# Patch-stage attention with v as the stationary operand in column tiles, denominators by ones, masked k copies on ScalarE, and one rotary addition

**Profile.** One profiled execution on the slowest core, in us unless ns is written; L12 is line 12 of the kernel. 1 busy time (PEld: TensorE's weight loads), 2 busy tenths in 40 slices (PEclk: granted clock), 3 DMA queues, 4 the chain that ended last, 5 costly groups with the idle time before them and its releaser, 6 DMA issues. The chain is left out here.

```text
span 1221.2 us, 28747 instructions
## 1 busy us (share of the span) xinstructions
PE 1092.7 (89%) x8047; PEld 776.4 (64%) x8047; DVE 997.0 (82%) x3190; ACT 681.1 (56%) x1706; POOL 327.2 (27%) x1026
## 2 busy tenths in 40 slices
PE   6999999999789999920499999999999999899998
PEld 4788878888654444400388655555555555799997
DVE  4899999999747769989643699999999998777774
ACT  1444343444334359989343378787877777444442
POOL 0124434334100000000000344344444443433330
PEclk9999999999879999965699999999999999799999
DMA  5111111110000014666200010000000000000000
GB/s 206 52 41 40 39 39 39 39 41 23 2 0 1 0 40 175 207 195 209 65 1 0 1 44 0 0 0 1 2 2 0 0 0 1 6 28 26 26 26 31
DMA packets 23721, 50.19 MB, mean 41 GB/s; under 512 B 3536, under 2 KB 8688, under 8 KB 23664
## 3 DMA queue, kind: packets, MB, share of 16 engines
q1 hardware_dynamic: 23520, 48.72, 12.1%
q10 hardware_dynamic: 144, 0.79, 0.2%
HBM read 32.72 MB, written 16.78 MB: 41 GB/s over the span
## 5 line engine op out<-in xcount | busy, mean ns | idle before, releaser
L1894 PE MATMUL down_out<-ffn_down,x_all 128*128 128x256 f32 x312 | 72.2, 393 | 71.3 <-ACT x_all L1878 71.1
L1894 PEld LDWEIGHTS down_out<-ffn_down,x_all 128*128 128x128 f32 x312 | 60.2, 197 | 83.5 <-ACT x_all L1878 72.8
L340 PE MATMUL patch_hy<-patch_w_patch,patch_patches 128*128 128x256 f32 x384 | 97.8, 408 | 7.8 <-DMA patch_patches<-in_patches 7.1
L1157 PE MATMUL layer_pj<-ffn_gate,layer_xT 128*128 128x384 f32 x256 | 99.7, 512 | 1.4 <-ACT layer_xT L1233 1.4
L473 ACT ACTIVATE patch_probs<-patch_probs 128x512 f32<-128x512 f32 x64 | 40.3, 630 | 96.3 <-DVE patch_probs L598 96.3
L340 PEld LDWEIGHTS patch_hy<-patch_w_patch,patch_patches 128*128 128x128 f32 x384 | 75.0, 202 | 23.3 <-DMA patch_w_patch<-in_w_patch 7.1
L1545 PE MATMUL wide_prod<-x_all,ffn_gate 128*128 (+1 forms) x192 | 85.4, 601 | 0.7 <-ACT x_all L1578 0.7
L1545 PE MATMUL wide_prod<-x_all,ffn_up 128*128 (+1 forms) x192 | 82.6, 592 | 0.0
L1239 ACT ACTIVATE layer_probs<-layer_sc 128x512 f32<-128x512 f32 x128 | 69.5, 595 | 1.9 <-PE layer_sc L1179 0.4
L448 ACT COPY patch_v_diag<-patch_v_rows 64x32 f32<-64x32 f32 x128 | 27.9, 218 | 69.0 <-PE patch_ao L379 62.2
L1545 PEld LDWEIGHTS wide_prod<-x_all,ffn_up 128*128 128x128 f32 x192 | 36.5, 190 | 45.9 <-issue 44.5
(11 more groups left out here) (269 smaller groups left out, 2982.5 us busy)
## 6 DMA issues: line engine op xcount, KB each, us to landing
patch_patches<-in_patches SPq DMA_DIRECT2D x32, 384.0 KB, 3.0
up_rows_dram<-wide_magic_x SPq DMA_DIRECT2D x48, 256.0 KB, 2.0
x_all<-up_rows_dram SPq DMA_DIRECT2D x24, 512.0 KB, 4.5
out<-experts_result SPq DMA_DIRECT2D x32, 128.0 KB, 1.7
patch_w_patch<-in_w_patch ACTq DMA_DIRECT2D x1, 768.0 KB, 6.1
patch_ffn_raw<-in_ffn_gate SPq DMA_DIRECT2D x1, 768.0 KB, 6.7
patch_ffn_raw<-in_ffn_up SPq DMA_DIRECT2D x1, 768.0 KB, 8.1
patch_ffn_raw<-in_ffn_down SPq DMA_DIRECT2D x1, 768.0 KB, 9.4
```

Source lines behind the costliest of these rows:

```text
L340: mm = pe.matmul(hy[:, 0:D], patches[:, s, c], w_patch[:, c], start=c == 0, stop=c == PC - 1)
L1157: mm = pe.matmul(pj[:, 0:QKV], xT[:, s, c], w_qkv[late][:, c], start=c == 0, stop=c == KC - 1)
L1894: mm = pe.matmul(out[:, s, 0:D], whole[:, s, c], w_down[:, c], start=c == 0, stop=c == FC - 1)
```

**Old kernel.**

| | PE | DVE | ACT | POOL |
|---|---|---|---|---|
| busy in the whole span, us | 1092.7 | 997.0 | 681.1 | 327.2 |
| busy in 200 to 250 us (patch stage), us of 50 | 48.16 | 46.77 | 20.86 | 20.46 |

**Reference program.**

```python
def _L0_attn_ref(x, Wq, Wk, Wv, Wo):      # H = 16 heads, G = 4 heads for each k and v head, hd = 16
    q, k, v = x @ Wq, x @ Wk, x @ Wv
    ...
    q, k = _rope(q, ...), _rope(k, ...)   # pairs (x0*cos - x1*sin, x0*sin + x1*cos)
    ...
    scores = jnp.einsum('bhqd,bhkd->bhqk', q, k) / jnp.sqrt(jnp.float32(D))
    p = jax.nn.softmax(scores, axis=-1)
    o = jnp.einsum('bhqk,bhkd->bhqd', p, v)
    o = o.transpose(0, 2, 1, 3).reshape(B, S, D)
    return o @ Wo
```

**Patch.**

- In the patch stage, v (spread over the two key halves) becomes the stationary operand, 32 columns wide, and the turned probabilities move. Four such products stand in four column tiles of the array. Four more products with ones give every denominator, already spread over the rows that need it. The result comes out turned, so `transpose_attn` and ScalarE's `keep_aT` go.
- The division becomes Ln and Exp on ScalarE (`invert`), and three VectorE operations of 256 columns: a Newton step with its sign turned, and the product that writes `aT`. `residual` subtracts instead of adding.
- The masked copies of k (`spread_k`) move from VectorE, two of 64 x 256, to ScalarE, four of 64 x 128 with the mask as the scale.
- The two rotary additions of 160 columns become one of 320, in the patch stage and in the layer stage.
- The order of the steps changes: PE turns x ahead of the embedding, and q and k right behind it; VectorE softens ahead of the division; ScalarE inverts behind `spread_v`, and copies qT and k ahead of `keep_probsT`.

```diff
--- before.py
+++ after.py
@@ -233,10 +233,11 @@
         qT = sb("qT", [P, 2, 2, 2, SEQ])
         k_diag = sb("k_diag", [P, 2, 2, 2, SEQ])
         v_rows = sb("v_rows", [P, 2, GROUPS * HD])
-        v_diag = sb("v_diag", [P, 2, 2, 2, 2, HD + 1])
+        v_diag = sb("v_diag", [P, 2, 2, 2, 2 * HD])
+        ones = sb("ones", [P, 2 * HD])
         probs = sb("probs", [P, 2, 4, 2 * P])
-        rden = sb("rden", [P, 16])
-        attn = sb("attn", [P, 2, 2, P])
+        log_den, near_inv, close = sb("log_den", [P, 2 * P]), sb("near_inv", [P, 2 * P]), sb("close", [P, 2 * P])
+        minus_inv = sb("minus_inv", [P, 2 * P])
         aT = sb("aT", [P, 2, 2, 2, SEQ])
         probsT = sb("probsT", [P, 2, 4, 2 * P])
         top = sb("top", [P, 2, 2, 8])
@@ -274,8 +275,8 @@
         qkt_done, qt_ready, kd_ready = sem("qkt_done"), sem("qt_ready"), sem("kd_ready")
         v_ready = sem("v_ready")
         scores_done, exp_done = sem("scores_done"), sem("exp_done")
-        pv_done, norm_steps = sem("pv_done"), sem("norm_steps")
-        at_done, at_ready, y_done, out_steps = sem("at_done"), sem("at_ready"), sem("y_done"), sem("out_steps")
+        pv_done, inv_steps, norm_steps = sem("pv_done"), sem("inv_steps"), sem("norm_steps")
+        at_ready, y_done, out_steps = sem("at_ready"), sem("y_done"), sem("out_steps")
 
 
         FRONT = 3
@@ -373,18 +374,13 @@
                 wait_for(pe, pt_ready, 2 * (n + 1))
                 wait_for(pe, v_ready, SPREAD_V * (n + 1))
                 wait_for(pe, at_ready, n)
-                for pair in range(8):
-                    img, t = pair // 4, pair % 4
-                    at = pair * 2 * (HD + 1)
-                    mm = pe.matmul(ao[:, at:at + 2 * (HD + 1)], probsT[:, s, t, img * P:(img + 1) * P],
-                                   v_diag[:, s, img, t % 2].rearrange("p g d -> p (g d)"), start=True, stop=True)
+                for img in range(2):
+                    for t in range(4):
+                        cols = slice(img * P, (img + 1) * P)
+                        pe.matmul(ao[32 * t:32 * t + 32, cols], v_diag[:, s, img, t % 2], probsT[:, s, t, cols], start=True, stop=True)
+                for t in range(4):
+                    mm = pe.matmul(ao[32 * t:32 * t + 32, 2 * P:4 * P], ones[:, :], probsT[:, s, t], start=True, stop=True)
                 mm.then_inc(pv_done, 1)
-
-            def transpose_attn(n, s):
-                wait_for(pe, norm_steps, 2 * (n + 1))
-                for img in range(2):
-                    mm = pe.transpose(ao[:, img * P:(img + 1) * P], attn[:, s, img], identity[:, :])
-                mm.then_inc(at_done, 1)
 
             def output(n, s):
                 wait_for(pe, at_ready, n + 1)
@@ -407,20 +403,18 @@
             def step(t, i, s, has, late):
                 if has(3):
                     scores(t - 3, 1 - s)
+                if has(1):
+                    transpose_x(t - 1, 1 - s)
                 if has(0):
                     embed(t, s, i)
-                if has(1):
-                    transpose_x(t - 1, 1 - s)
-                if has(4):
-                    transpose_attn(t - 4, s)
+                if has(2):
+                    transpose_qk(t - 2, s)
                 if has(3):
                     transpose_probs(t - 3, 1 - s, 0)
                 if has(1):
                     project(t - 1, 1 - s)
                 if has(3):
                     transpose_probs(t - 3, 1 - s, 1)
-                if has(2):
-                    transpose_qk(t - 2, s)
                 if has(4):
                     output(t - 4, s)
                 if has(3):
@@ -446,7 +440,7 @@
                 for img in range(2):
                     for par in range(2):
                         nc.scalar.copy(
-                            v_diag[par * SEQ:(par + 1) * SEQ, s, img, :, par, 0:HD],
+                            v_diag[par * SEQ:(par + 1) * SEQ, s, img, :, par * HD:(par + 1) * HD],
                             v_rows[img * SEQ:(img + 1) * SEQ, s, par * 32:par * 32 + 32].rearrange("p (j d) -> p j d", j=2),
                         ).then_inc(v_ready, 1)
 
@@ -456,11 +450,16 @@
                 nc.scalar.copy(qT[:, s].rearrange("p g a q -> p a g q"),
                                xq[:, 0:2 * TILE].rearrange("p (a g q) -> p a g q", a=2, g=2)).then_inc(qt_ready, 1)
 
-            def keep_aT(n, s):
-                wait_for(act, at_done, n + 1)
-                wait_for(act, y_done, n - 1)
-                nc.scalar.copy(aT[:, s].rearrange("p a g q -> p g a q"),
-                               ao[:, 0:2 * P].rearrange("p (g a q) -> p g a q", g=2, a=2)).then_inc(at_ready, 1)
+            def spread_k(n, s):
+
+                half = GROUPS * HD
+                wait_for(act, scores_done, 2 * (n - 1))
+                for rl in range(2):
+                    for par in range(2):
+                        ins = nc.scalar.activation(k_diag[rl * half:(rl + 1) * half, s, :, par],
+                                                   xq[0:half, 2 * P:3 * P].rearrange("p (g k) -> p g k", g=2),
+                                                   ACT.Copy, scale=k_mask[0:half, par:par + 1])
+                ins.then_inc(kd_ready, 1)
 
             def keep_probsT(n, s, rl):
                 wait_for(act, pt_done, 2 * n + rl + 1)
@@ -472,6 +471,13 @@
                 wait_for(act, soft_steps, 4 * n + 2 * rl + 2)
                 nc.scalar.activation(part, part, ACT.Exp, scale=scale).then_inc(exp_done, 1)
 
+            def invert(n, s):
+                wait_for(act, pv_done, n + 1)
+                nc.scalar.activation(log_den[:], ao[:, 2 * P:4 * P], ACT.Ln).then_inc(inv_steps, 1)
+                wait_for(act, inv_steps, 2 * n + 1)
+                wait_for(act, norm_steps, after(n, 2 * (n - 1) + 2))
+                nc.scalar.activation(near_inv[:], log_den[:], ACT.Exp, scale=-1.0).then_inc(inv_steps, 1)
+
             def beside(t):
 
                 if isinstance(t, int) and t >= TILES + 2:
@@ -480,19 +486,19 @@
             def step(t, i, s, has, late):
                 if has(2):
                     spread_v(t - 2, s)
-                if has(3):
-                    exponent(t - 3, 1 - s, 0)
+                if has(4):
+                    invert(t - 4, s)
                 if has(1):
                     keep_xT(t - 1, 1 - s)
                 if has(3):
+                    exponent(t - 3, 1 - s, 0)
                     exponent(t - 3, 1 - s, 1)
-                if has(4):
-                    keep_aT(t - 4, s)
+                if has(2):
+                    keep_qT(t - 2, s)
+                    spread_k(t - 2, s)
                 if has(3):
                     keep_probsT(t - 3, 1 - s, 0)
                     keep_probsT(t - 3, 1 - s, 1)
-                if has(2):
-                    keep_qT(t - 2, s)
                 beside(t)
 
             over(act, step, (TILES,), DEPTH, PEEL, 4)
@@ -538,10 +544,11 @@
             nc.vector.memset(magic[:], MAGIC)
             nc.vector.memset(v_diag[:], 0.0).then_inc(consts_ready, 1)
             dve.wait_ge(consts_ready, 1)
+            nc.vector.memset(ones[:], 0.0).then_inc(consts_ready, 1)
+            nc.vector.memset(spare[:], 0.0).then_inc(consts_ready, 1)
+            dve.wait_ge(consts_ready, 3)
             for par in range(2):
-                part = slice(par * SEQ, (par + 1) * SEQ)
-                for s in range(2):
-                    nc.vector.memset(v_diag[part, s, :, :, par, HD:HD + 1].rearrange("p a b c -> p (a b c)"), 1.0).then_inc(consts_ready, 1)
+                nc.vector.memset(ones[par * SEQ:(par + 1) * SEQ, par * HD:(par + 1) * HD], 1.0).then_inc(consts_ready, 1)
             dve.wait_ge(b_patch_loaded, 16)
 
             def front(n, s):
@@ -571,20 +578,9 @@
                 nc.vector.tensor_tensor(by_sin[:].rearrange(flat), pj[:, 0:QK], sin_t[:], ALU.mult).then_inc(rope_steps, 1)
                 wait_for(dve, qkt_done, n - 1)
                 dve.wait_ge(rope_steps, first + 2)
-                for e in range(2):
-                    nc.vector.tensor_tensor(qk[:, s, :, e], by_cos[:, :, e], by_sin[:, :, 1 - e], ALU.add).then_inc(rope_steps, 1)
+                nc.vector.tensor_tensor(qk[:, s], by_cos[:], by_sin[:, :, ::-1], ALU.add).then_inc(rope_steps, 2)
                 wait_for(dve, v_ready, SPREAD_V * (n - 1))
                 nc.vector.tensor_copy(v_rows[:, s], pj[:, QK:QKV]).then_inc(rope_steps, 1)
-
-            def spread_k(n, s):
-                wait_for(dve, qt_ready, n + 1)
-                wait_for(dve, scores_done, 2 * (n - 1))
-                half = [GROUPS * HD, 2, 2, SEQ]
-                k_t = xq[0:GROUPS * HD, 2 * P:3 * P].rearrange("p (g k) -> p g k", g=2)[:, :, None, :].broadcast_to(half)
-                own = k_mask[0:GROUPS * HD, None, :, None].broadcast_to(half)
-                for rl in range(2):
-                    ins = nc.vector.tensor_tensor(k_diag[rl * half[0]:(rl + 1) * half[0], s], k_t, own, ALU.mult)
```

(26 more changed lines are left out.)

**Effect.** New time over old: 0.9889, so faster.

The changed kernel takes 1206.11 us in the median of 4 runs (1204.75 to 1211.50), against 1220.93 us for the kernel before in the same comparison: a ratio of 0.9889, with a 95% interval of 0.985 to 0.9929. That is 14.8 us between the medians. The profiled execution took 1206.33 us, and its span is 1204.3 us against 1221.2.

A forecast was written before the change was run, and what follows sets the result against it. VectorE's sum was taken to set the patch-stage step, provided TensorE's fell as well. 18 us from the patch stage and 4 from the layer stage made 22 us less: 1200 us, range 1186 to 1214.

The forecast's parts named there:

- The patch stage was to give 18 us: Patch stage: VectorE's step shortens by 0.55 us after overlap, times 32 tiles, 18 us.
- DVE closes the loop, PE follows: Patch stage: VectorE's sum sets the step before and after, while TensorE loses about 1 us a step.
- the predicted 1.3 us a tile: Patch stage, TensorE: products with v fall from 1.93 us a tile to about 1.3, including the products with ones.
- 0.81 us less, of which I count 0.55: Patch stage, VectorE: loses 2.58 us a step, gains 1.25 and 0.52; 0.81 less, counted as 0.55 for overlap and waits.
- the two additions of 1.10 us: Patch stage, VectorE: two rotary additions, 1.10 us a step, become one of 320 columns, estimated at 0.52.
- the 0.26 us set aside for overlap: Patch stage, VectorE: 0.81 us a step counted as 0.55, for overlapping neighbours and three new operations waiting for each other.
- The mis-sized term in the patch stage: Patch stage, VectorE: the one rotary addition of 320 columns, estimated at 0.52 us from a layer-stage row.
- The layer stage's 4 us: Layer stage: two additions of 0.324 us become one of about 0.52; 0.07 us for each of 64 tiles, 4 us.
- The way to slower: Patch stage: ScalarE's k copies delay turned probabilities about 1 us a step, 0.45 more than saved; 1236 us, slower chance 0.05.

**Why the prediction was right, and which of its terms were not.**

The forecast was 1200 us, 22 less than before, with a range of 1186 to 1214. Measured were 1206.1 us and 14.8 less. The patch stage was to give 18 us and gave 15.1 in the profiled execution; the layer stage was to give 4 and gave 0.4.

**Main cause.** The masked copies of k left VectorE. With this part alone in the kernel before the time was 1207.3 us, a ratio of 0.9889, which is the ratio of the whole change. With the copies put back on VectorE in the changed kernel it was 1237.3 us, 15 us above the kernel before. VectorE filled the step on both sides (46.77 and then 46.35 busy of 50 us), the copies occupied 0.87 us of it, and putting them back lengthened the step by as much, from 9.21 to 10.08 us. ScalarE had the room: it does the four smaller copies, 0.356 us each, in its idle time.

**"DVE closes the loop, PE follows": right, with a limit close behind.** The forecast had VectorE's sum set the step, before and after, and TensorE fall by about 1 us a step and stay below it. TensorE's products with v did fall to the predicted 1.3 us a tile. It now waits in each step, 14.3 us in 26 steps for ScalarE's copies of the turned probabilities. But the two engines were closer than the forecast said. With the copies of k on ScalarE alone, TensorE was busy 50.00 of 50 us at a step of 9.12; with the one addition besides, VectorE's busy time fell to 43.32 of 50 us, TensorE stayed at 50.00, and the time was 1205.2, no better than 1206.1. The new products then took TensorE out of the way and put about as much on VectorE. The division rose from 0.66 to 1.245 us a step, and 9.21 us is again VectorE's sum. What the new products, division and order cost depends on how much else VectorE has to do. While the copies of k stood on VectorE, they cost 21 us (1237.3 against 1216.2 with the one addition alone). With the copies on ScalarE and the two additions they cost 10.6 us (1217.8 against 1207.3). With the copies on ScalarE and the one addition they cost nothing that the runs can tell (1206.1 against 1205.2). So the one addition has its worth in the changed kernel, where VectorE sets the step: with the two additions put back there the time was 1217.8 us, 11.7 more. Where TensorE filled the step, it gave 2.1 us (1207.3 to 1205.2).

The Trainium skill's page "TensorEngine Tiling (Array Packing)" says in "PSUM Bottleneck" that tiling speeds up TensorE but not the emptying of PSUM, which may become the limit. This case agrees in part: TensorE fell from 48.16 to 45.06 busy of 50 us, and the division that reads the products' result from PSUM became 0.585 us a step longer on the engine that was full. But it grew because it is done in another way, by three operations of 256 columns in place of one of 16 and one of 256.

**"0.81 us less, of which I count 0.55": the sum came out, its terms did not.** The step fell by 0.53 us, and that this is so near to 0.55 is luck. Of the forecast's terms, the two additions of 1.10 us were to become one of 0.52, a gain of 0.58. Start to start they fell only from 0.977 to 0.662, and the product ahead of them took 0.07 more, so they gave 0.24. Put into the kernel before by itself, the one addition was worth 6.3 us. The copies and the division together gave 0.285 us (0.87 + 0.66 - 1.245), where the forecast's durations gave 0.23. A stall of 0.83 us in two of 16 steps, 0.10 a step, was gone: in these two the granted clock of TensorE had been 0.50 for 3.4 us, which no term of the forecast covers. Small delays of other operations took about 0.10 back. So the 0.26 us set aside for overlap was used up by the addition. The 0.53 us of the loop would be 17 us in 32 steps; the whole stage, with its first steps and its emptying, ended 15.1 us sooner.

**The mis-sized term in the patch stage: the new addition, 0.736 us and not 0.52.** The estimate was scaled from an operation of the layer stage. In the patch stage GpSimd rounds the later weights at the same time. The timeline of the changed kernel (start, duration):

```profile
220.49 0.51 POOL L188 TENSOR_TENSOR patch_ffn_room<-patch_ffn_room,patch_magic 128x192 f32<-128x192 f32 x1
220.56 0.78 DVE L581 TENSOR_TENSOR patch_qk<-patch_by_cos,patch_by_sin 128x320 f32<-128x320 f32 x1
...
221.08 0.63 POOL L190 TENSOR_TENSOR patch_ffn_room<-patch_ffn_room,patch_magic 128x192 f32<-128x192 f32 x1
```

The addition starts inside one of GpSimd's operations and takes 0.78 us, and GpSimd's next one takes 0.63 instead of 0.51. With GpSimd's rounding left out (one run), the addition took 0.493 us, and the step fell to 8.90: GpSimd's work costs the changed step 0.3 us, and the forecast had no term for it. The Trainium skill's page "SBUF — State Buffer" says in "Who interferes with whom" that a VectorE instruction with two SBUF inputs contends with a GpSimd instruction that reads SBUF. The run without the rounding agrees, 0.493 against 0.736 us.

**The layer stage's 4 us did not come.** There the forecast took 0.07 us off each of 64 tiles. In the first of its two layers most steps take 5.36 to 5.39 us on both sides. The timeline of the layer stage before:

```profile
783.86 0.81 DVE L1383 TENSOR_TENSOR layer_turned<-layer_pj,ffn_up 128x640 f32<-128x640 f32 x1
...
784.71 0.56 DVE L1390 TENSOR_TENSOR layer_qk<-layer_turned 128x160 f32<-128x160 f32 x2
...
785.18 0.22 DVE L1392 COPY layer_v_rows<-layer_pj 128x64 f32<-128x64 f32 x1
```

and after:

```profile
769.52 0.81 DVE L1379 TENSOR_TENSOR layer_turned<-layer_pj,ffn_up 128x640 f32<-128x640 f32 x1
...
770.43 0.49 DVE L1385 TENSOR_TENSOR layer_qk<-layer_turned 128x320 f32<-128x320 f32 x1
...
770.84 0.22 DVE L1387 COPY layer_v_rows<-layer_pj 128x64 f32<-128x64 f32 x1
```

The one addition takes 0.41 us start to start where the two took 0.47, but it starts 0.91 us behind the product's start and not 0.85. From the product to the next copy it is 1.32 us both times. From the first of these products to the last of both layers it is 348.1 us before and 347.7 after.

**The way to slower did not open.** It had ScalarE's copies of k delay the turned probabilities, and so VectorE. The delay is there (TensorE's wait of 0.55 us a step). It costs nothing, because VectorE still has work when TensorE stands.

**What to carry to other kernels.**

Where two engines are both nearly full (here 48.16 and 46.77 of 50 us), work taken from one brings gain only down to the other's sum. Price each part of a change on each full engine by start-to-start times in its own stage. A rearrangement that relieves one and loads the other pays only where the relieved one sets the step: here it cost 21 us, 10.6 us or nothing, as VectorE's other work became less. Moving small work to the engine that has idle time gave by itself as much as the whole change. Look at the granted clock of every step that is compared, too: two steps at the lower level made a fifth of the difference between the loops here. A duration taken from another stage holds only if the same neighbours run there at the same moments: an addition that takes 0.49 us in one stage took 0.74 beside GpSimd's operations in the other.

**What the runs showed of the hardware that I had not expected.**

- The price of a two-input VectorE operation beside GpSimd depends on when they happen to meet. The pair of additions took 0.79 us in some steps of the kernel before and 1.19 in others. The one addition took 0.70 in most changed steps, and 0.50 in three of the five in which VectorE's loop turns over. With k on ACT and one addition it took 0.41, start to start, though GpSimd rounded the weights there too. The timelines show what differs: how long the operation of GpSimd that is under way still runs when the addition starts. With 0.43 us left the addition took 0.70 start to start, with 0.22 left 0.50, and with 0.06 to 0.13 left 0.41, as without GpSimd's rounding. From the kernel with k on ACT and one addition:

```profile
217.20 0.51 POOL L188 TENSOR_TENSOR patch_ffn_room<-patch_ffn_room,patch_magic 128x192 f32<-128x192 f32 x1
217.58 0.49 DVE L586 TENSOR_TENSOR patch_qk<-patch_by_cos,patch_by_sin 128x320 f32<-128x320 f32 x1
217.79 0.65 POOL L190 TENSOR_TENSOR patch_ffn_room<-patch_ffn_room,patch_magic 128x192 f32<-128x192 f32 x1
```

- The one addition starts 0.06 to 0.07 us later behind the operation ahead of it than the first of two did, in both stages, and also with GpSimd's rounding left out (0.585 us from the product's start to the addition's, against 0.515 before). What in it costs that was not tried.
